# First head pair of a fused attention block: two value products ahead of the first scores, other PSUM banks, and five zero fillers spread between the units

**Trace summary.** The page is one execution under the profiler, slowest core; times in us unless marked ns, Lnnn a source line. Parts: engine busy times, 40 slices in busy tenths (PEclk is TensorE's granted clock), DMA queues, the critical chain, the costliest instruction groups (busy, mean ns, idle before and its releaser), DMA issues.

```text
span 250.0 us, 4492 instructions; the slowest of 8 cores (248.4 to 250.0 us)
## 1 busy us (share of the span) xinstructions
PE 236.8 (95%) x1440; PEld 158.2 (63%) x1440; DVE 182.9 (73%) x621; ACT 158.4 (63%) x488; POOL 120.3 (48%) x116
## 2 busy tenths in 40 slices
PE   7998987799989999989999999899999999999995
PEld 5876755456646758555756575555667665666865
DVE  2875688776997894989575649796675996645694
ACT  2256239377757466576678765879668578585473
POOL 1124449594649757864361715444807080224434
PEclk9999999999999999999999999999999999999999
DMA  6990000000000000000000000000000000000011
GB/s 135 294 336 21 0 0 1 0 3 0 4 0 1 0 3 1 1 3 0 0 3 0 0 4 0 1 3 0 0 4 0 0 0 3 1 0 4 0 31 52
DMA packets 4342, 5.69 MB, mean 23 GB/s; under 512 B 608, under 2 KB 2912, under 8 KB 4192
## 3 DMA queue, kind: packets, MB, share of 16 engines
q1 hardware_dynamic: 3616, 5.18, 7.0%
q10 hardware_dynamic: 704, 0.24, 0.4%
HBM read 4.89 MB, written 0.52 MB: 22 GB/s over the span
## 4 chain that ended last, share of the span: by engine, by line
PE 78%; DVE 8%; ACT 7%; POOL 3%; issue 2%; DMA 2%; DVEq 0%; POOLq 0%
PE banks L543 16%; PE banks L557 14%; PE banks L577 13%; PE banks L610 6%; PE banks L397 4%; PE banks L519 4%; PE banks L400 3%; PE banks L398 3%; PE banks L523 3%; PE banks L520 3%; ACT probs L793 3%; PE banks L590 3%; PE banks L405 2%; PE banks L418 2%; DMA X<-in_L_attn_x_dram 2%
## 5 line engine op out<-in xcount | busy, mean ns | idle before, releaser
L793 ACT ACTIVATE probs<-probs,negmax 128x512 f32<-128x512 f32 (+3 forms) x128 | 70.5, 556 | 24.3 <-DVE negmax L1144 24.3
L1144 DVE CUSTOM_DVE_ANT_0 probs<-banks,causal 128x512 f32<-128x512 f32 (+3 forms) x128 | 56.0, 485 | 31.0 <-PE banks L543 30.8
L805 ACT ACTIVATE probsT<-banks 128x512 f32<-128x512 f32 (+3 forms) x128 | 48.5, 435 | 29.9 <-PE banks L557 29.7
L1312 POOL TENSOR_TENSOR rot<-rot,tables 128x512 f32<-128x512 f32 x30 | 38.8, 1292 | 59.5 <-DVE rot L1104 58.3
L557 PEld LDWEIGHTS banks<-ident,probs 128*128 128x128 f32 x320 | 35.0, 141 | 29.3 <-ACT probs L793 14.1
L543 PE MATMUL banks<-rot 64*128 64x512 f32 (+3 forms) x256 | 47.2, 468 | 1.7 <-ACT probsT L805 1.7
L557 PE MATMUL banks<-ident,probs 128*128 128x128 f32 x320 | 46.4, 280 | 0.0
L1318 POOL TENSOR_TENSOR rot<-rot 128x512 f32<-128x512 f32 x30 | 38.4, 1281 | 2.4
L577 PE MATMUL banks<-probsT,V 128*64 128x128 f32 (+3 forms) x256 | 38.2, 439 | 0.0
L543 PEld LDWEIGHTS banks<-rot 64*128 64x128 f32 x256 | 20.8, 185 | 18.4 <-ACT probsT L805 8.7
L793 ACT ACTIVATION_READ_ACCUMULATOR probs<-probs,negmax 128x1 f32 x128 | 24.6, 192 | 0.0
(11 more groups left out here) (108 smaller groups left out, 339.4 us busy)
## 6 DMA issues: line engine op xcount, KB each, us to landing
wn<-in_L_attn_W_qkv_dram SPq DMA_DIRECT2D x1, 1024.0 KB, 8.7
probsT<-in_L_ffn_Wi_dram SPq DMA_DIRECT2D x2, 256.0 KB, 5.0
probsT<-in_L_ffn_Wo_dram SPq DMA_DIRECT2D x2, 256.0 KB, 6.1
wn<-in_L_attn_W_qkv_dram SPq DMA_DIRECT2D x1, 512.0 KB, 11.1
WoT<-in_L_attn_W_o_dram SPq DMA_DIRECT2D x1, 512.0 KB, 11.8
tables<-in_cos_q_dram SPq DMA_DIRECT2D x1, 256.0 KB, 9.3
tables<-in_sin_q_dram SPq DMA_DIRECT2D x1, 256.0 KB, 9.6
tables<-in_cos_k_dram SPq DMA_DIRECT2D x1, 256.0 KB, 9.7
```

The lines of the kernel that those rows point to most:

```text
L793: ex = act.activation(probs[:, a, cols], probs[:, a, cols], ACT.Exp, scale=-1.0, bias=negmax[:, a, i:i + 1], accum_out=den[:, p % 2, i, a: ...
L805: cp = act.activation(probsT[:, a, 0:i + 1, i * P:(i + 1) * P], of.rearrange("p (j c) -> p j c", c=P), ACT.Copy)
L1144: mx = dve.tensor_tensor_reduce(probs[:, a, cols], unit_bank(pair, u, a)[:, at:at + (i + 1) * P], causal[:, S - (i + 1) * P:S], -1.0, 3e38 ...
L1312: pool.tensor_tensor(rot[:, r, n + 1, :], rot[:, r, n + 1, :], tables[:, n + 1, :], ALU.mult).then_inc(sin_done, 1)
```

**Starting point.**

| | before |
|---|---|
| device time, median of 3 (lowest to highest) | 252.43 us (252.41 to 253.28) |
| time of the profiled execution | 252.88 us |
| its span, slowest core (all cores) | 250.0 us (248.4 to 250.0) |
| PE busy | 236.8 us (95%) |
| DVE busy | 182.9 us (73%) |
| ACT busy | 158.4 us (63%) |
| POOL busy | 120.3 us (48%) |
| PE share of the chain that ended last | 78% |
| PE busy, 28 to 36 us / 36 to 48 us / 48 to 70 us | 8.00 / 8.04 / 22.00 us |
| DVE busy, 60 to 70 us | 9.93 us |

**Task.**

```python
# x: (16, 512, 128); 16 heads of 64; 8 experts, top 2
x = x + 0.5 * ffn(layernorm(x))        # softmax router, top 2 of 8, expert = Wi[e] @ Wo[e], no activation
h = layernorm(x)
q, k, v = h @ W_qkv                    # rotary embedding on the first 32 of 64 columns of q and k
p = softmax(causal(q @ k.T) / 8)
x = x + (p @ v) @ W_o
x = x + 0.5 * ffn(layernorm(x))
```

**Change tried.** Two value products (V 0 and V 1) come between the projections of pair 0 and those of pair 1, with one filler ahead of each of V 0, V 1, K and Q of pair 1, and one ahead of the scores; the fillers ahead of the first projection go from 6 to 4. V 1, Q of pair 1 and Q of pair 2 get banks of their own. V 4 to V 7 move to later places, up to pair 2, and the projections of pair 2 to before the second half of unit 1's transposes. POOL lowers three weight pieces in the prologue in place of one (and those of pair 0). DVE subtracts the last 128 columns of pair 0's rotated Q first, by itself, and the other 384 after; it takes the second sequence's layer-norm statistics in the prologue, and rotates Q of pair 1 after the maxima of unit 1 rather than before. The load of the second sequence is issued before that of W_o.

```diff
-WARM_PARTS = 6
-WARM_QUERY = 4
-WARM_SCORES = 7
+WARM_PARTS = 4
+FIRST_VALUES = 2
+WARM_BETWEEN = 1
+WARM_SCORES = 1
...
+FIRST_EXTRAS = {
+    (0, 'mid'): [('V', 0, 2)],
+    (0, 'post'): [('V', 0, 3)],
+    (0, 'late'): [('T1', 1, 0)],
+    (1, 'end'): [('L1', 1, 0), ('V', 0, 4)],
+    (1, 'late'): [('V', 0, 5)],
+    (2, 'post'): [('V', 0, 6)],
+    (2, 'end'): [('V', 0, 7)],
+}
...
-ELSEWHERE = {("K", 0, 1): 6, ("V", 0, 0): 7}
+ELSEWHERE = {("K", 0, 1): 6, ("V", 0, 0): 5, ("V", 0, 1): 2, ("Q", 0, 1): 7, ("Q", 0, 2): 7}
...
-LOWER_WEIGHTS = {0: (2, 3), 1: (4,), 2: (5,)}
+FIRST_LOWER_WEIGHTS = (1, 2, 3)
+LOWER_WEIGHTS = {1: (4,), 2: (5,)}
...  PE, scores
+                        if pair == 0 and u == 1:
+                            pe.wait_ge(shared_read_act, shared.read["act"]("V", 0, 0, FIRST_VALUES - 1))
+                            pe.wait_ge(first_rest, 1)
...  PE, prologue
                         project(0, 0, 0, ("K", "Q"), WARM_PARTS)
+                        for i in range(FIRST_VALUES):
+                            keep_warm(banks[:, UNIT_BANKS[0], :], WARM_BETWEEN)
+                            values(0, 0, i)
+                        keep_warm(banks[:, UNIT_BANKS[0], :], WARM_BETWEEN)
                         project(0, 0, 1, ("K",))
-                        values(0, 0, 0)
-                        keep_warm(banks[:, UNIT_BANKS[3], :], WARM_QUERY)
+                        keep_warm(banks[:, UNIT_BANKS[0], :], WARM_BETWEEN)
                         project(0, 0, 1, ("Q",))
-                        keep_warm(banks[:, UNIT_BANKS[3], :], WARM_SCORES)
+                        keep_warm(banks[:, UNIT_BANKS[0], :], WARM_SCORES)
...  PE, pair 0
+                            if not started:
+                                project(b, nsh, pn)
                             run(extras(p, "end", first, last), b)
                             turn_probs(b, 0, p, 1, (1,))
-                            if not started:
-                                project(b, nsh, pn)
...  DVE, first pair
-                        dve.tensor_tensor(rot[:, 0, 0, :], rot[:, 0, 0, :], rot[:, 0, 1, :], ALU.subtract).then_inc(qk_sum, 1)
+                        for cols, done in ((slice(S - P, S), qk_sum), (slice(0, S - P), first_rest)):
+                            dve.tensor_tensor(rot[:, 0, 0, cols], rot[:, 0, 0, cols], rot[:, 0, 1, cols], ALU.subtract
+                                              ).then_inc(done, 1)
...  DVE, prologue
                         norm_stats("", 0, 0)
+                        dve.wait_ge(x_in, 16)
+                        norm_stats("1", 0, 1, ("each",))
                         norm_apply("", 0, 0)
+                        norm_stats("1", 0, 1, ("all",))
...  DVE, pair 0
                             maxima(b, p, 0)
                             own(b, p, "a", first, last)
-                            if not started:
-                                rotate(0, 0, 1, 0)
...
                             maxima(b, p, 1)
+                            if not started:
+                                rotate(0, 0, 1, 0)
...
-                            invert(b, 0, p)
                             if not started:
                                 rotate(b, nsh, pn, 0)
                                 rotate(b, nsh, pn, 2)
+                            invert(b, 0, p)
...  POOL, prologue
-                        lower_weights(1)
+                        for n in FIRST_LOWER_WEIGHTS:
+                            lower_weights(n)
...  POOL, pair 0
                                 sum_rotated(0, 0, 1, 0)
+                                norm_rstd("1", b, 1)
```

More of the change, by code:

```diff
@@ L73 @@
 }
-FIRST_VALUES = {
-    'mid': [('V', 0, 1), ('V', 0, 2)],
-    'post': [('V', 0, 3)],
-}
-PROLOGUE = [("T1", 0, 0), ("L1", 0, 0), ("T", 0, 0), ("K", 0, 0), ("Q", 0, 0), ("K", 0, 1), ("V", 0, 0), ("Q", 0, 1)]
+FIRST_EXTRAS = {
[6 more added lines that the diff above has]
+    (2, 'end'): [('V', 0, 7)],
+}
+PROLOGUE = [("T1", 0, 0), ("L1", 0, 0), ("T", 0, 0), ("K", 0, 0), ("Q", 0, 0), ("V", 0, 0), ("V", 0, 1), ("K", 0, 1),
+            ("Q", 0, 1)]
 SHARED_BANKS = [3, 4]
-ELSEWHERE = {("K", 0, 1): 6, ("V", 0, 0): 7}
+ELSEWHERE = {("K", 0, 1): 6, ("V", 0, 0): 5, ("V", 0, 1): 2, ("Q", 0, 1): 7, ("Q", 0, 2): 7}
 EPILOGUE = [("O", 0, NPAIR // 2 - 1), ("T2", 0, 0), ("L2", 0, 0)]
 VECTOR = {
-    (0, 'c'): [('S1', 1)],
     (0, 'e'): [('A1', 1)],
@@ L115, in extras @@
 def extras(p, slot, first, last):
-    own_values = FIRST_VALUES.get(slot, []) if first and p == 0 else []
-    return own_values + [u for u in jobs(EXTRAS, p, slot, first, last)
-                         if not (first and u[0] == "V" and u[1] == 0 and u[2] < QT)]
+    if first and (p, slot) in FIRST_EXTRAS:
+        return FIRST_EXTRAS[(p, slot)]
+    if first and p == 0:
+        return []
+    return jobs(EXTRAS, p, slot, first, last)
 def before(p):
@@ L146, in whole_order @@
             else:
-                order += slot("mid") + slot("post") + slot("end") + qk + slot("late")
+                order += slot("mid") + slot("post") + qk + slot("end") + slot("late")
     return order + [("R", B - 1, NPAIR - 1)] + [(k, B - 1, i) for k, _, i in EPILOGUE]
@@ L230, in build @@
                            + [("Y2", B - 2, t) for t in TAIL_TILES])
-            stats = asb("stats", [P, QT, 6])
-            meanvar = asb("meanvar", [P, QT, 2])
-            var_eps = asb("var_eps", [P, QT])
+            stats_of = [asb(f"stats{n}", [P, QT, 6]) for n in range(2)]
+            meanvar_of = [asb(f"meanvar{n}", [P, QT, 2]) for n in range(2)]
+            var_eps_of = [asb(f"var_eps{n}", [P, QT]) for n in range(2)]
             rstd = asb("rstd", [P, QT])
@@ L315, in build @@
                 asem(n) for n in ("shift_done", "expo_done", "gate_done", "z_adds", "summed", "out_done"))
-            first_raw, first_sin, first_turned, first_cos, halved, padded, sin_done, qk_sum = (
-                asem(n) for n in ("first_raw", "first_sin", "first_turned", "first_cos", "halved", "padded", "sin_done",
+            first_rest, first_raw, first_sin, first_turned, first_cos, halved, padded, sin_done, qk_sum = (
+                asem(n) for n in ("first_rest", "first_raw", "first_sin", "first_turned", "first_cos", "halved", "padded", "sin_done",
                                   "qk_sum"))
@@ L358, in values_piece, with moments @@
                 return W_PIECES.index((2, half)) + 1
+            def moments(w, b, sh):
+                n = int(w == "1" and b + sh == 1)
+                return stats_of[n], meanvar_of[n], var_eps_of[n]
             def unit_no(pair, u, a):
@@ L567, in weigh_values @@
                             pe.wait_ge(shared_read_act, shared.read["act"]("V", b, sh, QT - 1 if p == 0 else 2 * QT - 1))
-                        if not start:
+                        if start:
+                            pe.wait_ge(shared_read_dve, shared.read["dve"]("Q", 0, 0, 2))
+                        else:
                             pe.wait_ge(o_done, k)
@@ L854, in prologue @@
                         act.activation(rot[:, 0, 0, :], bank_of("Q", 0, 0, 0), ACT.Copy).then_inc(first_raw, 1)
-                        values(0, 0, 0, True)
+                        for i in range(FIRST_VALUES):
+                            values(0, 0, i, True)
                     def body(b, first, last):
@@ L866, in body @@
                             exps(b, p, 0)
-                            run(extras(p, "mid", first, last), b, first)
                             if started:
+                                run(extras(p, "mid", first, last), b, first)
                                 exps(b, p, 1)
@@ L871, in body @@
                             else:
+                                run(extras(p, "mid", first, last)[:-1], b, first)
                                 copy_pt(b, 0, p, 0)
                                 exps(b, p, 1)
+                                run(extras(p, "mid", first, last)[-1:], b, first)
                             if started:
                                 copy_r(b, sh, pp, first and p == 1)
-                            run(extras(p, "post", first, last), b, first)
+                            if started:
+                                run(extras(p, "post", first, last), b, first)
                             copy_pt(b, 0, p, 1, (0,))
+                            if not started:
+                                run(extras(p, "post", first, last), b, first)
                             exps(b, p, 2)
@@ L908, in tile_stats @@
                     def tile_stats(b, i):
+                        stats = stats_of[0]
                         dve.wait_ge(edge_done, i // 2 + 1)
@@ L913, in tile_stats, with norm_stats @@
                         return dve.bn_stats(stats[:, i, :], X[:, b * QT + i, :])
-                    def norm_stats(w, b, sh):
+                    def norm_stats(w, b, sh, parts=("each", "all")):
                         k = norms("T" + w, b, sh)
```

(17 more changed lines are left out.)

**Outcome.** Run time went down by 0.66%.

The changed kernel takes 250.72 us (median of 4 runs, 250.6 to 250.9), the one before 252.86 us in the same comparison: a ratio of 0.9934, interval 0.991 to 0.9957. The medians differ by 2.1 us, the ratio of runs says 1.7 us. It is faster, by less than the 3.4 us that were forecast.

What follows compares the result with a forecast made beforehand. The prediction took PE, 95% busy, to bound the kernel: 1.9 us of fillers plus 3.7 us of idle time minus 2.2 us gives 3.4 us, so 249.0 us, 8 in 10 between 247.2 and 251.2.

Steps and rivals of the forecast that it cites:

- Faster, at 249.0 us, between 247.2 and 251.2: Whole kernel: 249.0 us, 8 in 10 between 247.2 and 251.2; faster by over 0.5% given 0.86.
- Eight fillers are worth 1.9 us: Between the input's transposes and first scores, fillers go from 17 to 9; at 0.23 us each, 8 give 1.9 us.
- the low part was ready: Ahead of the first projection: two fillers' 0.5 us holds if the input's low part is ready by the third matmul.
- the rotation would move ahead with the projection: Before pair 0's scores: Q's rotation moves ahead with the projection, released after 128 columns; first scores 1.0 us earlier.
- The fillers, not the rotation, hold the first scores: Ahead of pair 0's scores: rotated Q is done at 32.46 us, the last fillers at 33.2 us, so fillers hold them.
- Idle time: 3.7 us vanish in pair 0 and 1.5 to 2 us come back: Pair 0's four PE waits, 3.7 us together, go; new waits on ACT and, in pair 1, DVE return 1.5 to 2.
- POOL's three lowered pieces might delay the first scores: Slow case: 3.9 us of lowering on POOL delays Q times cosine; with stretched pairs, 254.0 us; slower by over 0.5%: 0.05.
- the later value products stretch pair 1: Same slow case, 254.0 us: V units pushed into pairs 1 and 2, DVE busy 9.93 of 10 us, stretch those pairs.

**Why the prediction was right in direction and too large.**

Starts of pairs (marks) are counted here on each core from the transposes of the normalised input. A core is called undisturbed where neither its clock fell nor one of its DVE operations was held up later than in the other cores.

**Main cause.** The changed kernel gained 1.5 us on an undisturbed core, not 3.4, because only the eight zero matmuls that left PE paid (1.87 us of PE work, 1.3 us of time); of the 3.9 us of waiting that went out of pair 0, 3.7 us came back in pairs 1 and 2, where PE now waited for DVE's queue. With the eight fillers put back into the changed kernel, and its new banks, order and places kept, it took 252.55 us, a ratio of 0.9998 (0.996 to 1.0035) to the kernel before: the whole gain was gone. With them in place the rest of the change brought pair 3 forward by only 0.2 us. The cut needs the new order all the same: taken alone it brought pair 3 forward by 0.65 us.

- *Faster, at 249.0 us, between 247.2 and 251.2.* Measured 250.72 us. The direction held and the time lies in the range; the gain of 3.4 us was about twice what was measured, 2.1 us by the medians and 1.7 us by the ratio.
- *Eight fillers are worth 1.9 us.* As PE work that is right; as time in this kernel it was 1.3 us. Two of the eight stood ahead of the first projection and covered its wait for the low part of the input: with them gone, the third matmul there waits 0.28 us for DVE and starts no earlier (2.71 us after the transposes, 2.72 before). The prediction took 0.5 us for them, on the condition that the low part was ready, which it called nearly the case. With it fell the claim that the rotation would move ahead with the projection. The first scores came 0.6 us earlier, not 1.0, with V 1 done besides.
- *The fillers, not the rotation, hold the first scores.* True for the first 0.6 us only. With the same eight taken out of the old order and nothing else changed, PE waited 0.81 us for the rotated Q, and 0.65 us were gained at pair 3. V 1 in that place makes use of the wait; so order and fillers are worth 1.5 us together, 0.65 us with the cut alone and 0.2 us with the order alone.
- *Idle time: 3.7 us vanish in pair 0 and 1.5 to 2 us come back* (2.2 in the sum). This is the step that failed: it put 1.5 us of gain on the waits, and they gave 0.2 us. Pair 0 became shorter by 6.0 us, 2.1 us by three value products fewer and 3.9 us by waits, about as forecast. But pair 1 became 3.0 us longer with the same work, and pair 2 0.7 us beyond its two more value products, so 3.7 us came back; the rows name 1.09, 0.40, 0.99 and 0.43 us of it. The prediction named the right engine, DVE, and did not add up its queue: from 31 to 51 us DVE had no gap but one of 0.77 us, and it reached the maxima of pair 1 at 46.68 us, 5.2 us behind the start of their scores.
- *DVE's operations cost what they cost before.* This stood unsaid behind the sum. The low part of the router input took 0.77 us on DVE before the change, when a POOL operation began 0.29 us behind it, and 1.66 us after, when one began 0.15 us ahead of it. Holding that POOL operation back until DVE was done made it 0.69 us, moved pair 2 ahead by 0.97 us and gave 249.13 us, 1.6 us under the changed kernel, a part of which is that no core's clock fell there. This one collision is worth two thirds of what the whole change gained on an undisturbed core, and it shows that DVE's queue held the pair.
- *POOL's three lowered pieces might delay the first scores.* They did not: the product of Q with the cosine ended at 30.78 us on core 3, ahead of DVE's subtraction at 31.74 us. Nor did the later value products stretch pair 1, which holds two before and after; in pair 2 they account for 1.4 of 2.1 us.
- *The clock* was in no term. Cores 1 and 6 of the profiled execution, the two that came last to this stage in that execution, ran 56 to 58 us at a granted clock of 0.50 of full, the lower of the two levels (1.2 GHz), and were 1.3 to 1.5 us behind the others from there on; PE had been busy 0.90 of 2.00 us in 44 to 46 and 1.02 of 2.00 us in 52 to 54. With eight fillers put into the two gaps of PE there no core had a mean clock under 0.996 in ten executions, where each of four had one or two at 0.993 without them, and the time was 250.54 us, the same as without. What the slowest core lost to the clock was there lost to a collision of DVE with POOL on other cores, 0.93 us; the kernel before had such cores too, 3 and 6, which started pair 4 and all later ones 1.3 us late and had its longest spans, 249.8 and 250.0 us.

What stays open: how the 2.1 us between the medians split between the 1.5 us of an undisturbed core and the disturbances, since different cores are hit in each execution; and what shifts the starts of DVE and POOL against each other by the few nanoseconds that decide on which cores the collision comes.

**What to carry to other kernels.**

When waits of the busiest engine are to be removed, add up the other engines' queues from there to the next point where all meet: here PE came 6.6 us earlier to the scores of pair 1 and DVE 2.6 us earlier to their maxima (46.68 us in place of 49.16 us on core 3, whose transposes started 0.13 us later), and DVE's was the one that set the pair. A wait's named releaser is no proof that it limits: an exchange in ACT's order that removed PE's wait of 1.09 us for ACT left the next pair at 31.95 us, where it was. And for a program on eight cores read the marks of a stage on every core, undisturbed ones and slowest ones apart, since the metric is the slowest core's and may hide a part of a gain or add to it.

**What the runs showed of the hardware.**

DVE operations became longer when POOL ran beside them, but only some. POOL's products and sums of 128x512 took 1.27 to 1.6 us each. The DVE subtraction `xT_lo<-xT_full,xT_hi`, with both inputs in SBUF, took 0.69 us alone and 1.66 us where a POOL operation of 1.27 us had begun 0.15 us ahead of it, and ended 0.55 us behind that one; where DVE began first, by 0.29 us, it took 0.77 us and the POOL operation 1.62 us. The little `chosen<-expo,taken` of 128x32 took 0.19 or 1.32 us, the latter about the length of a whole POOL operation. Operations with one input in a PSUM bank kept theirs beside POOL: `rot<-banks,tables` took 0.67 to 0.69 us and the maxima 0.68. The Trainium skill, in "SBUF — State Buffer", section "SBUF: two separate sides", says that DVE and GpSimd share one pair of ports under an exclusive lock, held for a whole instruction and wanted by DVE where it has two SBUF inputs (against a GpSimd instruction that reads SBUF) or runs in a two-port mode. The traces agree: 1.66 us with POOL beside it, 0.69 us with POOL held.

The order of the two starts decides, and some 0.01 us were enough for one more collision. The kernel before during pair 2, core 0 and then core 3, DVE and the POOL operation beside it:

```profile
67.04 0.19 DVE L1031 TENSOR_TENSOR taken<-rank,rank_table 128x32 f32<-128x32 f32 x1
68.32 0.18 DVE L1039 TENSOR_TENSOR chosen<-expo,taken 128x32 f32<-128x32 f32 x1
67.04 1.33 POOL L1312 TENSOR_TENSOR rot<-rot,tables 128x512 f32<-128x512 f32 x1
```
```profile
67.08 1.30 DVE L1031 TENSOR_TENSOR taken<-rank,rank_table 128x32 f32<-128x32 f32 x1
68.41 1.32 DVE L1039 TENSOR_TENSOR chosen<-expo,taken 128x32 f32<-128x32 f32 x1
67.06 1.27 POOL L1312 TENSOR_TENSOR rot<-rot,tables 128x512 f32<-128x512 f32 x1
```

By the starts in the trace POOL's operation begins 5 ns ahead of `taken` on core 0, which keeps its 0.19 us, and 19 ns ahead on core 3, where it takes 1.30 us. The profiled executions of all eight kernels show the same for `taken` and `chosen`: with POOL's start 7 ns or more ahead (at most 28) they took 1.29 to 1.33 us each time, with 4 ns or less 0.19 us each time, and at 5 or 6 ns either. Core 0 lost a POOL operation's length on two of these small operations (`inv_scaled`, 1.24 us, and `gate`, 1.17 us), core 3 on three. Core 3 still started pair 3 with the others, reached pair 4 1.3 us later, and never made it up.
